# Gathering the mixture's results per tile, by a count from the routing, instead of after all 23 stores

**Profile.** One profiled execution on the slowest core, in us unless ns is written; L12 is line 12 of the kernel. 1 busy time (PEld: TensorE's weight loads), 2 busy tenths in 40 slices (PEclk: granted clock), 3 DMA queues, 4 the chain that ended last, 5 costly groups with the idle time before them and its releaser, 6 DMA issues.

```text
span 1242.5 us, 16324 instructions
## 1 busy us (share of the span) xinstructions
PE 1080.2 (87%) x4800; PEld 743.0 (60%) x4800; DVE 839.1 (68%) x2340; ACT 670.5 (54%) x1265; POOL 676.6 (54%) x785
## 2 busy tenths in 40 slices
PE   6879999964989999999967999999925778999997
PEld 6336878843656676667737447888713445555653
DVE  6783887764868887887726856777733577767561
ACT  2436767742556676567532348777623345445433
POOL 4005556615998888876633035666165666654330
PEclk9899999986999999999985999999955889989897
DMA  8663767731000000000002035777410000000000
GB/s 270 231 235 108 225 207 241 248 92 34 16 11 14 16 14 13 12 5 1 2 0 69 1 107 175 244 240 247 148 40 28 17 18 26 13 22 9 9 17 17
DMA packets 67927, 106.96 MB, mean 86 GB/s; under 512 B 8320, under 2 KB 46208, under 8 KB 67840
## 3 DMA queue, kind: packets, MB, share of 16 engines
q1 hardware_dynamic: 57856, 85.46, 20.8%
q0 software_dynamic: 9984, 20.47, 6.1%
HBM read 79.16 MB, written 26.74 MB: 85 GB/s over the span
## 4 chain that ended last, share of the span: by engine, by line
PE 58%; POOL 16%; DVE 12%; issue 7%; ACT 5%; DMA 2%; POOLq 0%; SPq 0%; DVEq 0%; ACTq 0%
PE bank L192 7%; POOL wr L534 4%; PE bank L359 3%; PE bank L360 3%; PE bank L361 3%; PE bank L376 3%; PE bank L378 3%; PE bank L377 3%; PE bank L370 3%; PE bank L357 3%; PE bank L951 3%; PE bank L1440 3%; PE bank L945 2%; PE bank L1461 2%; POOL got L534 2%
## 5 line engine op out<-in xcount | busy, mean ns | idle before, releaser
L506 POOL DMA_INDIRECT spare_all<-xs,list_row x184 | 190.9, 1038 | 234.0 <-PE bank L357 128.4
L672 DVE TENSOR_TENSOR hid_lo<-hid,hid_hi 128x512 fp32r<-128x512 f32 x184 | 127.0, 692 | 76.0 <-issue 50.6
L452 ACT ACTIVATE hid<-bank,b_up_of 128x512 f32<-128x512 f32 x184 | 125.6, 684 | 6.8 <-PE bank L361 1.3
L451 ACT ACTIVATE hid_hi<-bank,b_up_of 128x512 fp32r<-128x512 f32 x138 | 95.3, 690 | 44.8 <-PE bank L361 24.1
L192 PEld LDWEIGHTS bank<-ident,spare_all 128*128 128x128 f32 x504 | 66.8, 155 | 67.6 <-issue 59.0
L1039 ACT ACTIVATE gate_b<-bank,head_rstd 128x128 f32<-128x128 f32 x256 | 73.1, 371 | 57.4 <-POOL head_rstd L1156 56.9
L192 PE MATMUL bank<-ident,spare_all 128*128 128x128 f32 x504 | 84.0, 293 | 20.5 <-DVE spare_all L564 17.2
L534 POOL DMA_INDIRECT got<-ys,y_slots x64 | 68.9, 1077 | 40.9 <-DMA ys<-spare_all 26.8
L452 ACT ACTIVATE hid<-bank,cols_sb 128x512 f32<-128x512 f32 x64 | 44.0, 687 | 85.1 <-PE bank L357 77.7
L359 PE MATMUL bank<-xh,wr 128*128 128x512 f32 x184 | 82.4, 448 | 0.4 <-issue 0.2
L1704 DVE TENSOR_TENSOR gate_b<-bank,spare_all 128x512 f32<-128x512 f32 x64 | 43.0, 687 | 53.3 <-PE bank L1461 50.8
(11 more groups left out here) (282 smaller groups left out, 2845.7 us busy)
## 6 DMA issues: line engine op xcount, KB each, us to landing
wr<-wq SPq DMA_DIRECT2D x92, 512.0 KB
ys<-spare_all SPq DMA_DIRECT2D x46, 256.0 KB
wq<-wr SPq DMA_DIRECT2D x16, 512.0 KB, 5.8
got<-in_w_mlp SPq DMA_DIRECT2D x8, 512.0 KB, 5.9
xs<-spare_all SPq DMA_DIRECT2D x16, 256.0 KB, 2.3
spare_all<-xs,list_row POOLq DMA_INDIRECT x184
out_x<-X SPq DMA_DIRECT2D x8, 256.0 KB
got<-ys,y_slots POOLq DMA_INDIRECT x64
```

The costliest lines, as they stand in the source:

```text
L452: nc.scalar.activation(hid[:, n % HC], bank[up_bank(n)][:], ACT.Gelu_apprx_tanh, bias=bias).then_inc(s["gelu_done"], 1)
L506: g.indirect_dma_start(out=xin[:, j % XIN, b], out_offset=None, in_=xs, in_offset=bass.IndirectOffsetOnAxis(ap=list_row[:, n:n + 1], axis=0))\
L672: v.tensor_tensor(hid_lo[:, q], hid[:, n % HC], hid_hi[:, q].bitcast(F32), ALU.subtract).then_inc(s["lo_done"], 1)
```

**Starting point.**

| | before |
|---|---|
| time, median of 3 runs | 1239.61 us (1237.63 to 1248.48) |
| profiled execution, time | 1244.28 us |
| profiled execution, span | 1242.5 us |
| PE (TensorE) busy | 1080.2 us, 87% of the span |
| DVE (VectorE) busy | 839.1 us, 68% |
| POOL (GpSimd) busy | 676.6 us, 54% |
| ACT (ScalarE) busy | 670.5 us, 54% |
| mean granted TensorE clock | 0.922 |

**Task.**

```python
x = x + 0.5 * mixture(layernorm(x))      # 1 shared and 8 routed MLPs, the 2 best experts of each token
x = x + attn0(layernorm(x))              # gated linear recurrence over 8 heads ("mix")
x = x + 0.5 * mixture(layernorm(x))
x = x + 0.5 * ternary_ffn(layernorm(x))
x = x + linear_attention(layernorm(x))
x = x + 0.5 * ternary_ffn(layernorm(x))  # the last three are one stage ("l1")

def mixture(x):
    shared = gelu(x @ Wfc_s + bfc_s) @ Wproj_s + bproj_s
    gate = two largest of softmax(x @ Wr), normalized to sum 1
    return shared + sum over e of gate[:, e] * (gelu(x @ Wfc[e] + bfc[e]) @ Wproj[e] + bproj[e])
```

**Patch.** VectorE derives from the routing, for each of tiles 0 and 1, how many leading blocks can hold rows of it (`find_stores`): the blocks ahead of the last expert, and those that the last expert has begun by the end of that tile. It turns that into a count for each of the four store semaphores. GpSimd reads the counts into registers and waits for them, no longer for all 23 stores and no longer for `phase_done`. It issues tile 0's 8 gathers and, of tile 1's, all 8 in mix and 4 in l1. From tile 2 on the wait is for all stores. The engines that overwrite the store buffers in the stage behind wait for all stores themselves (`all_stored`). In mix, VectorE adds tile 0's rows and takes its statistics before it prepares the stage's constants; in l1 it prepares them at beat 1. In l1, tiles 0 and 1 are gathered into `got` and tiles 2 to 7 into `wr`. Once per launch 7 blocks of `ys` are written with input rows by one DMA, which SyncE waits for ahead of the first mixture's weight loads.

```diff
-        FETCHED, FETCHED_WIDE = 2, 6
+
+        FETCHED, FETCHED_WIDE = 2, TILES
...
+            g.iota(store_no[:], [[1, YOUT], [YOUT, -(-LISTED // YOUT)]], base=0, channel_multiplier=0,
+                   allow_small_or_imprecise_dtypes=True).then_inc(const_ready, 1)
...
         def rows_of(i, ring):
-            if ring == FETCHED:
-                return got[:, i % ring]
+            if i < FETCHED or ring == FETCHED:
+                return got[:, i % FETCHED]
             units = wr[:].rearrange("p r h l n -> p (r h l) n").bitcast(F32)
-            return units[:, 2 * (i % ring):2 * (i % ring) + 2].rearrange("p k (b e) -> p k b e", b=TB)
+            at = 2 * (i - FETCHED)
+            return units[:, at:at + 2].rearrange("p k (b e) -> p k b e", b=TB)
+
+
+        LEAST, LEAST_SOON = TOP * TILES, TILES
+
+        def rows_stored(pool, s, i):
+
+            if i == 0:
+                pool.wait_ge(*s.at("stores_known", 1))
+            if i < SOON:
+                for m in range(YOUT):
+                    least, most = (s.at("y_stored", 16 * len(range(m, blocks, YOUT)), m)[1] for blocks in (LEAST_SOON, LISTED))
+                    count = pool.value_load(stores_of[0:1, i, m:m + 1], min_val=least, max_val=most)
+                    pool.wait_ge(s["y_stored"][m], count)
+                    pool.sem_inc(waits_apart, 1)
+            if i == SOON:
+                all_stored(pool, s)
+
+        def all_stored(eng, s):
+            for m in range(YOUT):
+                eng.wait_ge(*s.at("y_stored", 16 * len(range(m, LISTED, YOUT)), m))
 
         def moe_fetch(pool, s, i, part_no, ring):
 
             k, b = part_no // TB, part_no % TB
             if part_no == 0:
-                if i == 0:
-                    pool.wait_ge(*s.at("spots_ready", 1))
-                    for m in range(YOUT):
-                        pool.wait_ge(*s.at("y_stored", 16 * len(range(m, LISTED, YOUT)), m))
+                rows_stored(pool, s, i)
                 if i >= ring:
                     pool.wait_ge(*s.at("combined", i - ring + 1))
             n = i * TB + b
...
+                steps.done(v.tensor_copy(upto_tile[:], upto[:, EXPERTS - 1].rearrange("p (i b) -> p i b", b=TB)[:, 0:SOON, TB - 1]))
+                steps.wait()
...
+            def find_stores():
+
+                by_buffer = [P, SOON, YOUT, -(-LISTED // YOUT)]
+                steps.link(v.tensor_tensor(begun[:], upto_tile[:].unsqueeze(2).broadcast_to([P, SOON, TILES]),
+                                           block_starts[:, 0:SOON], ALU.is_gt))
+                steps.link(v.tensor_reduce(blocks_upto[:], begun[:], AX_X, ALU.add))
+                steps.link(v.tensor_scalar(blocks_upto[:], blocks_upto[:], begins[:, EXPERTS - 1:EXPERTS], None, ALU.add))
+                for i in range(SOON):
+                    ins = v.tensor_scalar(filled[:, i], store_no[:], blocks_upto[:, i:i + 1], None, ALU.is_lt)
+                steps.link(ins)
+                steps.link(v.tensor_reduce(stores[:], filled[:], AX_X, ALU.add))
+                for m in range(YOUT):
+                    ins = v.tensor_scalar(stores_of[:, :, m], stores[:, :, m], 16.0, float(s.at("y_stored", 0, m)[1]), ALU.mult, ALU.add)
+                ins.then_inc(s["stores_known"], 1)
...
                     find_biases()
+                    find_stores()
...
             for n in range(2 * TOP * TB):
                 moe_fetch(pool, moe, n // (TOP * TB), n % (TOP * TB), FETCHED)
-                if n == TOP * TB - 1:
+                if n == TOP * TB + TB - 1:
                     x_root(0)
...
+            combine(0, 0)
+            combine(0, 1)
+            x_stats(0)
             steps.link(v.memset(no_carry[:], 0.0))
...
-            combine(0, 0)
-            combine(0, 1)
-            x_stats(0)
             rest_of_x(0)
+
+            all_stored(dve, moe)
             for n in range(MIX_SLOTS):
...
-            pe.wait_ge(s["consts"], 2)
-            pe.wait_ge(s["rows_ready"], 1)
             for beat in range(BEATS):
+                if beat == VK:
+                    pe.wait_ge(s["consts"], 2)
+                    pe.wait_ge(s["rows_ready"], 1)
...
+                if beat == VK:
+                    all_stored(act, moe)
...
             consts()
             for n in range(TOP * TB):
                 moe_fetch(pool, moe, 0, n, FETCHED_WIDE)
+            for n in range(TB):
+                moe_fetch(pool, moe, 1, n, FETCHED_WIDE)
+            pool.wait_ge(phase_done, 3)
...
                 if beat == STATS_1:
-                    for n in range(TOP * TB):
+                    for n in range(TB, TOP * TB):
                         moe_fetch(pool, moe, 1, n, FETCHED_WIDE)
...
+            def keep_biases():
...
+                if beat == CHUNK_0:
+                    dve.wait_ge(s["consts"], 2)
...
+                if beat == STATS_1:
+                    keep_biases()
...
+            sp.dma_start(ys[LEAST * TW:], t["x"][0:(LISTED - LEAST) * TW]).then_inc(ys_filled, 16)
+            sp.wait_ge(ys_filled, 16)
             moe_sp(sp, moe_s[0], True)
...
             moe_pool(pool, steps, moe_s[0], True)
-            pool.wait_ge(phase_done, 1)
             mix_pool(pool, steps, mix_s[0], moe_s[0])
             pool.wait_ge(phase_done, 2)
             moe_pool(pool, steps, moe_s[1], False)
-            pool.wait_ge(phase_done, 3)
             l1_pool(pool, steps, l1_s, moe_s[1])
```

More of the change, by code:

```diff
@@ L183, in macaron_kernel @@
         cols_dma, early_dma = sem("cols_loaded"), sem("setup_weights_loaded")
+        ys_filled = sem("ys_filled")
         early_loads = [(t1, "w1"), (t2, "w2"), (squares, "squares")]
@@ L233, in macaron_kernel @@
         ends = sb("ends", [P, EXPERTS])
+        SOON = 2
+        upto_tile = sb("upto_tile", [P, SOON])
+        begun = sb("begun", [P, SOON, TILES])
+        blocks_upto = sb("blocks_upto", [P, SOON])
+        store_no = sb("store_no", [P, YOUT, -(-LISTED // YOUT)])
+        filled = sb("filled", [P, SOON, YOUT, -(-LISTED // YOUT)])
+        stores = sb("stores", [P, SOON, YOUT])
+        stores_of = sb("stores_of", [P, SOON, YOUT], I32)
         begins = sb("begins", [P, EXPERTS])
@@ L263, in macaron_kernel @@
             marks_in=UNITS, rows_ready=1, xn_stored=16 * TILES,
-            table_ready=2, taken=LISTED, x_hi_ready=LISTED, x_lo_ready=LISTED, up_done=STEPS, gelu_done=STEPS, lo_done=STEPS - SHARED,
+            table_ready=2, stores_known=1, taken=LISTED, x_hi_ready=LISTED, x_lo_ready=LISTED, up_done=STEPS, gelu_done=STEPS, lo_done=STEPS - SHARED,
             down_done=STEPS, evicted=NBLK, back_in=NBLK, finished=NBLK, combined=TILES)
@@ L1527, in l1_pe, with l1_act @@
                     project(here(VK), K)
-        def l1_act(act, s):
+        def l1_act(act, s, moe):
             def normalize(i, n):
@@ L1721, in add_tile @@
                 dve.wait_ge(s["la_done"], i + 1)
[L1723 to L1732, removed]
+            def keep_biases():
+                rows4 = rows[0:2, 4 * P:8 * P].rearrange("r (k e) -> r k e", e=P)
+                hi4 = bias_hi.rearrange("r (k e) -> r k e", e=P)
+                steps.link(v.tensor_copy(bias_hi, rows[0:2, 4 * P:8 * P]))
+                v.tensor_scalar(bias_sign, ident[0:2, 1:2].broadcast_to([2, P]), 2.0, -1.0, ALU.mult, ALU.add)
+                for k in range(4):
+                    ins = v.scalar_tensor_tensor(bias_rows[:, k].rearrange("r (b e) -> r b e", e=P),
+                                                 rows4[:, k:k + 1].broadcast_to([2, TB, P]), ident[0:2, 1:2],
+                                                 hi4[:, k:k + 1].bitcast(F32).broadcast_to([2, TB, P]), ALU.mult, ALU.subtract)
+                ins.then_inc(s["rows_ready"], 1)
             for beat in range(BEATS):
@@ L1768, in macaron_kernel @@
         block = ctx.enter_context(nc.Block())
-        CONSTS_FIRST, CONSTS = 9, 14
+        CONSTS_FIRST, CONSTS = 9, 15
         @block.sync
@@ L1861, in _ @@
             act.wait_ge(phase_done, 3)
-            l1_act(act, l1_s)
+            l1_act(act, l1_s, moe_s[1])
         @block.vector
```

**After the run.** Change in run time: -2.5%.

The kernel with the change takes 1213.49 us (median of 4 runs, 1210.98 to 1215.55); the kernel before took 1244.05 us in the runs beside them (4 runs, 1237.63 to 1248.7). The ratio is 0.9752, 95% interval 0.9708 to 0.9796: 2.0 to 2.9% faster. The profiled execution has a span of 1211.5 us and a mean granted clock of 0.939 (before 1242.5 us and 0.922).

A forecast was written before the change was run, and what follows sets the result against it. TensorE was taken to bound the routed blocks (152.17 of 155 us), leaving gains only where mixtures end. Terms 14.5 + 15 + 2 - 2 - 1 = 28.5 us led from 1239.6 to about 1211 us, range 1202 to 1223 us in 8 of 10 cases.

The forecast's parts named there:

- The count: End of each mixture: tiles 0 and 1 need 18 or 19 of 23 blocks; gathers begin some 20 us before the last store lands.
- The gaps: Last copy to first addition: 14.5 us less behind the first mixture, 15 us less behind the second.
- While GpSimd has nothing else to do: Before the last store lands: GpSimd is free for early gathers, and 16 at about 1.25 us fit.
- I take off 1 us: In mix: weight splits, now behind the addition, end about when the split of x is due; 1 us lost.
- Counts and copy, 2 us: Store counts cost about 1 us of VectorE in each mixture; the 7-block copy should hide behind the shared MLP.
- 2 us for four gathers moved ahead in the last stage: Behind the second mixture: 4 of the 16 gathers after tile 0's statistics come earlier, saving 2 us.
- the sum: Whole kernel: 14.5 + 15 + 2 - 2 - 1 = 28.5 us less.
- The rival: Mixture ends: almost no block free, gathers still wait, copy and counts delay first blocks; about 1245 us; slower by over 1% 0.02.

**Why the prediction was nearly right, and where it missed.**

Forecast were 28.5 us less, from 1239.6 to 1211 us; measured were 30.6 us less, 1213.5 us against 1244.05 us in the same comparison (ratio 0.9752, 0.9708 to 0.9796). The kernel before varies, 1236.4 to 1249.4 us in 13 further runs. Against their median of 1239.7 us, close to the 1239.6 us that the forecast started from, the gain is 26 us, a little under the forecast.

The main cause is that the gathers of tiles 0 and 1 start when the blocks with their rows are stored. GpSimd then issues them while TensorE still works on the last blocks, and the first addition follows the last copy at once. The gap between them fell from 14.8 to 0.2 us behind the first mixture and from 15.1 to 0.7 us behind the second. With all else of the change kept and only the wait for all 23 stores put back, both gaps returned (14.4 and 14.5 us) and the kernel took 1236.8 us instead of 1214.0. Putting it back behind the second mixture alone gave 1230.0 us and brought back the second gap alone (14.6 us).

**The count.** Forecast: 18 or 19 of 23 blocks needed, gathers some 20 us before the last store lands. Tile 0 needed 18 blocks in the first mixture and 19 in the second. The first gather came 24 us before the last store landed in the first case (255.2 and 279.5 us; 18 us if the last copy had not come 6 us late) and 14.5 us before it in the second (882.9 and 897.4). Right in the blocks, and 20 us lies between two unlike ends. That 16 gathers fit in before the addition was not tried: the program puts tile 0's scale and shift behind the twelfth.

**The gaps.** Forecast 14.5 and 15 us less, measured 14.5 and 14.3. Right; they were read off the chain of the kernel before. The second had no slack: the addition began when the last gather had landed, 0.7 us behind the last copy.

**"While GpSimd has nothing else to do."** This step failed for the first mixture. It asked only whether GpSimd is free, not what else early gathers disturb. In the profile after, ScalarE stood for 4.4 us in the last block; TensorE behind it dropped to the lower clock; and the last copy came at 277.2 us, 6.1 us later than with the wait for all stores put back (271.1). In four profiles with early gathers there, ScalarE stood for 3.0 to 5.2 us at the same activation; in the three without, never. With 96 idle instructions put ahead of ScalarE's program the stall was gone, in the one profile taken, and the last copy came at 273.2 us. So most of the loss seems to hang on gathers and a certain place in an engine's program falling together. Why is open. A transfer of that engine's next instructions, held up by the gathers, would fit a fixed place. The Trainium skill, page "Runtime: NRT & Kernel Launch", section "Instruction fetch mechanics", says that each engine's instructions are streamed in by DMA in 16 KiB blocks, mostly hidden. The profile lists 39 packets of 16 KB on one queue of kind "instruction" and 48 of 8 KB on another, but none of them lies in the stall or ends it: there is none from 262.6 to 290 us. The 2.1 us that were left with the idle instructions are two VectorE operations that started 1.15 and 1.35 us later behind TensorE than with the wait put back, also for a reason that the trace does not name.

**"I take off 1 us" for the weight splits.** Mis-sized: 2.7 us. The forecast asked when VectorE would be done with them; what counted was that GpSimd ran beside them. Its product of 128 x 4 elements took 2.94 us instead of 0.20 and ended with the splits. With the splits held back until GpSimd was done, it took 0.47 us. The time of that kernel, 1214.2 us, did not fall, since its profile lost 4.8 us in the second mixture to a stall of the first kind, on VectorE.

**Counts and copy, 2 us.** Too high. With the wait for all stores put back, the last copy of the first mixture came 0.9 us later than in the kernel before; the second mixture took the same time (244.5 against 244.6 us).

**2 us for four gathers moved ahead in the last stage.** From the first addition to the second ternary addition 53.4 us pass with the wait put back, 52.2 in the profile after, 55.9 before: 2.5 to 3.7 us. Right in kind, a little small. No run separates the four gathers from the other edits of that stage, such as the constants that are prepared later.

**What the sum did not have.** The last stage is 11.4 us shorter in the profile after. Some 7 us of that come late in it. There the granted clock over 50 us is 0.93 in both profiles of the kernel before, 0.98 in the profile after and 1.00 with the wait put back, but also 0.93 with the splits held back. So a part of the 7 us is the clock; what makes it fall was not found. Over all runs the kernel with the wait put back has a ratio of 0.9960 (0.9931 to 0.9989) to the kernel before, 1 to 9 us less, and the medians are 2.9 us apart (1236.8 and 1239.7), while the early part of the last stage alone gives 2.5 us. So in the typical run less comes from the clock than the profiles show. The unforeseen losses (some 6 us in the first mixture, 2.7 us behind it) and this gain went against each other, which is why the sum came out close. The two gaps were worked out; that what was left nearly cancelled is luck.

The rival, that the routing leaves almost no block free, did not come true: tiles 0 and 1 did without the last 4 of the 23 stores in the first mixture and without the last 3 at least in the second.

**What to carry to other kernels.**

Where a stage starts behind "all of it is stored", look for the part that its first tiles need: a wait that ends last in the chain is worth its full length, and two such gaps of 15 us came off within 1 us of what the chain had shown. Before work is moved ahead into a busy stretch, ask what it shares with the engines there and not only whether its own engine is free: here 12 gathers cost the last blocks 5 to 8.5 us in four kernels and 2.1 us in a fifth. And place wide two-input VectorE operations where GpSimd isn't on the path; here that made the product short, though the kernel's time did not show it.

**What the runs showed of the hardware.**

A group of gathers issued by GpSimd can cost another engine 3 to 5 us at a fixed place of its program. Without the gathers at that time the stall was absent in three profiles. Moving that program by 96 instructions removed it in the one profile taken, and two VectorE operations there still started 1.15 and 1.35 us late. No packet of the profile's instruction queues lay in the stall or ended it. In the kernel with one more VectorE instruction a stall of 2.9 and one of 1.4 us appeared on VectorE, in a mixture where no other profile had any. Such stalls seem to come and go with edits that have nothing to do with them, so a difference of a few us between two kernels with gathers beside matmuls should be looked up in the waits first. A GpSimd operation of 0.20 us took 2.94 us beside VectorE operations with two SBUF inputs, ending with them. TensorE's granted clock was 1.00 up to the pause of 5.42 us that ScalarE's stall made and 0.50 from 272 to 277 us behind it, so that four transposes took 1.12 instead of 0.66 us.
